# A two-layer model on one core: the weights' stage in two parts, the experts' table sums in one row, and the low table product on GpSimd

## The chip, the cores and the metric

The kernel runs on one core of one Trainium2 chip. The metric is the device time of one execution in microseconds (us), smaller is better. Names of engines: TensorE (PE; its weight loads are PEld), VectorE (DVE), ScalarE (ACT), GpSimd (POOL) and SyncE (SP), which only issues transfers.

## The reference

Two layers work on tokens x of shape [4, 1024, 128]. A vector c per batch entry is turned into six rows of modulation (shift, scale and gate, twice), and each layer has an attention part and a feed-forward part.

```python
mod = (_silu(L0_c) @ L0_wmod).reshape(L0_c.shape[0], 6, 1, -1)
...
h = _layernorm(x, axis=-1) * (1 + ca) + sa
x = x + ga * _L0_attn_ref(h, L0_attn_W_dq, L0_attn_W_uq, L0_attn_W_dkv, L0_attn_W_uk, L0_attn_W_uv, L0_attn_W_o)
h = _layernorm(x, axis=-1) * (1 + cb) + sb
x = x + gb * _L0_ffn_ref(h, L0_ffn_weight, L0_ffn_bias)
...
x = x + ga * _L1_attn_ref(h, L1_attn_wq, L1_attn_wk, L1_attn_wv, L1_attn_wo)
h = _layernorm(x, axis=-1) * (1 + cb) + sb
x = x + gb * _L1_ffn_ref(h, L1_ffn_gamma, L1_ffn_beta, L1_ffn_w_q, L1_ffn_keys, L1_ffn_key_in, L1_ffn_key_out)
```

Layer 0 has causal attention in low-rank form (16 heads) and a linear layer on values rounded to a six-bit grid. Layer 1 has causal attention with rotary positions, and experts chosen by product keys:

```python
sim = jnp.einsum('pbnhd,hkpd->pbnhk', q, keys)
```

For each token and each of 8 heads, two lists of 32 similarities (`sim`) give their 8 best each, the 64 sums of pairs give the 8 best of 1024 experts, and

```python
o = jnp.einsum('bnd,bnhkd->bnhk', inputs, w_down)
o = jax.nn.gelu(o, approximate=False) * jax.nn.softmax(scores, axis=-1)
return jnp.einsum('bnhk,bnhkd->bnd', o, w_up)
```

where `w_down` and `w_up` are the rows of `key_in` and `key_out` (1024 x 128 each) of the chosen experts.

## The kernel before

The program is a row of stages, each its own block, with a barrier of all engines between two.

1. `weights` loads every weight and all of x, and turns what has to be turned. SP's queue carries nine small tables (with c), the four matrices of layer 1's attention (`w1`) and the four parts of `X`; ACT's queue carries `wmod` of both layers, the expert tables `keys`, `kin` (key_in) and `key_out`, then `wq`, `w_f0` and the batch norm's two vectors. PE first waits for `small`, counted over all thirteen tables with `w1`, and later for `loaded`, counted over `wmod`, `X` and all the expert tables. It transposes keys and key_in, multiplies `wmod` for the modulation, and ends with the product of `wq` and the keys that gives `w_sim`. The modulation rows go to memory and back to be spread over the partitions.
2. `blocks` does both layers' attention and layer 0's linear part as one stream of cycles, written out by hand: for every cycle each engine's steps stand in a fixed order. Cycles before 0 make the first projections of q and k, which SP stores to memory in 512-token chunks (`store_part`: 4 transfers of the first 32 rows with `stored_first`, then 4 of the other 96 rows, for q and for k) and loads again as operands of the scores (`load_operands`: `qop` on SP, and for the first quad of heads `kop` on ACT). In cycle -LEAD (-13) SP loads the operands of quad 0 (side 0), then those of the further quads. The first matmul that uses `qop` opens the attention.
3. `expert_input` normalises over the tokens of a batch.
4. `experts` works on 8 chunks w of 512 tokens. DVE finds the best keys (`find_top`: 64 MAX8, then 64 pairs of MATCH_VALUE_LOAD and FIND_INDEX8), adds pairs and picks (`choose`), weighs (`weigh_choice`), multiplies sums by gelu values (`gates`, 8 banks), scales the output (`gate_output`), splits expert numbers in a row and a column part (`split_ids`) and makes tables of ones and zeros (`hot_tables`): `hot_a` (64 rows in 16 groups; DVE makes 10 by comparison, and ACT 6 by an Abs each and one Relu over all six, `near_rows`), and `wts` (16 columns in 4 groups), which is multiplied by the probabilities' high and low halves (two products of 128x4096). PE then adds up, token by token, the outer products of the tables (`sums`, 1024 matmuls of 64x16 in four pairs of banks), so that each expert's weight stands in one place; `dot` makes x times every key_in, ACT takes its gelu, `gates` multiplies the two, and `output` multiplies by key_out. `similar` makes the similarities, `turn_picks` transposes what DVE chose. POOL only adds the result to X.

PE's order in a chunk is: half of the sums, then the similarities of chunk w+2 between the dots of w+1, the other half, `turn_picks(w+1)`, `output(w)`. Before the sums of chunk w it waits for DVE's tables and for ACT's:

```python
pe.wait_ge(hot_ready, w + 1)
pe.wait_ge(rows_ready, w + 1)
```

A window in what follows is the time from the start of one chunk's sums to that of the next.

## Time and profile before

| what | value |
| --- | --- |
| median of 3 runs | 1802.74 us (1800.21 to 1806.05) |
| the profiled execution | 1804.3 us, span 1802.6 us |
| PE busy | 1366.1 us (76% of the span) |
| DVE busy | 1292.1 us (72%) |
| ACT busy | 996.3 us (55%) |
| POOL busy | 491.4 us (27%) |
| `weights` | 0 to 54 us of the span |
| first projections | 54 to 106 us |
| attention and linear | 106 to 1268 us |
| `expert_input` | 1268 to 1285 us |
| `experts` | 1285 to 1802.6 us |

The busy shares are means over stages of different kinds: in the long middle stage PE, DVE and ACT are all dense, in the first 106 us none is for long, and in the last 517 us DVE and PE take turns with waits between. So each stage is read by itself.

### The profile page before, as it was taken

To read this page: it belongs to the slowest core of one execution; us is meant where nothing else is said; L and a number is where in the kernel's file an instruction comes from. 1 tells how busy PE (TensorE), PEld (TensorE's weight loads), DVE (VectorE), ACT (ScalarE), POOL (GpSimd) and SP (SyncE) were. 2 spreads that over 40 slices of the span, in tenths; PEclk is the share of its full clock that TensorE was granted. 3 is DMA by queue.
4 is the path that set the end of the run, shared out by engine and by line. 5 is a ranking of instruction groups with operands and counts; after the bars stand their busy time and mean duration, and the time that the engine had idled before them with its cause. 6 is when DMAs were issued, how large, how long until landed. Compare 5 with 4: busy or idle time off the path is not lost. (4 is left out here: it accounts for less than half of the span.)

```text
span 1802.6 us, 46015 instructions
## 1 busy us (share of the span) xinstructions
PE 1366.1 (76%) x18566; PEld 664.4 (37%) x18566; DVE 1292.1 (72%) x4238; ACT 996.3 (55%) x1708; POOL 491.4 (27%) x923
## 2 busy tenths in 40 slices
PE   3437898888888888888999899997517666767565
PEld 2212333333333323333333333332215455545555
DVE  1147787787787778688777777760896987899881
ACT  0204767666766766666766776666343444435440
POOL 0401433543543454444442342323100000000000
PEclk9657999999999999999999999999657777767776
DMA  5430411410410221220131131100000000000000
GB/s 139 129 114 1 144 44 39 143 33 28 139 49 28 80 82 53 81 80 28 37 130 48 34 130 51 49 8 1 1 1 4 9 9 3 9 9 9 4 10 14
DMA packets 76450, 90.22 MB, mean 50 GB/s; under 512 B 9150, under 2 KB 56583, under 8 KB 75791
## 3 DMA queue, kind: packets, MB, share of 16 engines
q1 hardware_dynamic: 70586, 82.17, 14.0%
q10 hardware_dynamic: 5652, 5.11, 1.1%
q8 instruction: 147, 2.41, 0.5%
q14 instruction: 65, 0.52, 0.1%
HBM read 46.62 MB, written 39.86 MB: 48 GB/s over the span
## 5 line engine op out<-in xcount | busy, mean ns | idle before, releaser
L1104 ACT ACTIVATE probs<-psum 128x512 f32<-128x512 f32 x1152 | 621.9, 596 | 305.6 <-PE psum L1334 302.9
L945 DVE TENSOR_REDUCE neg_two<-psum 128x2 f32<-128x1024 f32 (+3 forms) x480 | 495.5, 1078 | 167.9 <-PE psum L1291 167.2
L1334 PE MATMUL psum<-qop,kop 112*128 112x512 bf16 (+7 forms) x1536 | 360.0, 335 | 13.2 <-ACT probs L1104 12.8
L869 POOL TENSOR_SCALAR_AFFINE_SELECT probs<-probs 128x256 f32<-128x256 f32 (+1 forms) x640 | 230.4, 367 | 382.1 <-ACT probs L1104 368.1
L1354 PE MATMUL psum<-probs,vop 128*32 128x512 f32 (+3 forms) x3072 | 316.9, 508 | 4.1 <-ACT out_sb L1111 3.5
L945 DVE TENSOR_REDUCE neg_max<-psum 128x2 f32<-128x768 f32 (+3 forms) x224 | 194.0, 914 | 107.2 <-PE psum L1291 106.5
L2006 PE MATMUL psum<-x_wts,x_hot_a 64*64 64x16 f16 x8192 | 111.0, 193 | 170.7 <-issue 147.2
L1291 PE MATMUL psum<-kop,qop 48*128 48x512 bf16 (+3 forms) x1536 | 184.7, 341 | 39.4 <-DVE Y L987 17.6
L1334 PEld LDWEIGHTS psum<-qop,kop 112*128 112x128 bf16 (+1 forms) x1536 | 108.9, 98 | 241.8 <-ACT probs L1104 160.7
L1279 PE MATMUL psum<-mask_a,ident 128*128 128x128 bf16 x1024 | 107.2, 226 | 106.4 <-DVE neg_two L945 42.3
L2006 PEld LDWEIGHTS psum<-x_wts,x_hot_a 64*64 64x64 f16 x8192 | 105.3, 142 | 179.3 <-issue 177.2
L1699 POOL TENSOR_TENSOR X<-X,x_yg 128x512 f32<-128x512 f32 x8 | 14.4, 1802 | 500.9 <-DVE x_yg L1884 500.9
L1279 PEld LDWEIGHTS psum<-mask_a,ident 128*128 128x128 bf16 x1024 | 70.5, 100 | 186.7 <-DVE neg_two L945 67.3
L1354 PEld LDWEIGHTS psum<-probs,vop 128*32 128x32 f32 x3072 | 72.8, 109 | 152.7 <-issue 106.2
L1291 PEld LDWEIGHTS psum<-kop,qop 48*128 48x128 bf16 x1536 | 53.3, 96 | 105.0 <-DVE neg_two L945 28.8
L1810 DVE FIND_INDEX8 x_ids<-x_top,x_sim 128x8 uint16<-128x32 f32 x512 | 82.6, 185 | 0.0
L1875 DVE SCALAR_TENSOR_TENSOR x_gel<-psum,x_gel 128x512 f32<-128x512 f32 x64 | 40.5, 684 | 55.3 <-PE psum L2006 55.0
L1714 ACT ACTIVATE x_sim<-psum 128x512 f32<-128x512 f32 x32 | 19.0, 597 | 105.3 <-PE psum L1958 101.2
L1967 PE MATMUL psum<-h_t,key_in_t 128*64 128x256 f32 x512 | 69.7, 422 | 1.4 <-ACT x_gel L1721 1.4
L1734 ACT ACTIVATE x_e<-psum 128x256 f16<-128x256 f32 x8 | 3.1, 384 | 115.0 <-PE psum L1980 115.0
L2020 PE MATMUL psum<-key_out,x_gel 64*128 64x128 f32 x1024 | 62.3, 282 | 1.4 <-DVE x_gel L1875 1.4
L788 POOL TENSOR_TENSOR rstd<-tmp,half 128x8 f32<-128x8 f32 x12 | 19.8, 1653 | 156.2 <-DVE tmp L539 156.2
(222 smaller groups left out, 1718.6 us busy)
## 6 DMA issues: line engine op xcount, KB each, us to landing
q_products<-p_parts SPq DMA_DIRECT2D x28, 384.0 KB, 3.4
k_products<-p_parts SPq DMA_DIRECT2D x28, 384.0 KB, 3.8
qop<-q_products SPq DMA_DIRECT2D x64, 144.0 KB
kop<-k_products SPq DMA_DIRECT2D x62, 144.0 KB
qop<-q_products SPq DMA_DIRECT2D x64, 96.0 KB
kop<-k_products SPq DMA_DIRECT2D x62, 96.0 KB
q_products<-p_parts SPq DMA_DIRECT2D x14, 256.0 KB, 3.8
k_products<-p_parts SPq DMA_DIRECT2D x14, 256.0 KB, 3.9
```

The lines of the kernel that those rows point to most:

```text
L869: nc.gpsimd.affine_select(out=block_of, in_=block_of, compare_op=ALU.is_ge, fill=0.0, base=0, pattern=[[0, block_of.shape[1]], [1, P]], ch ...
L945: ins = nc.vector.tensor_reduce(dst, ring_pair(job)[:, :, at:at + len(pairs) * w] .rearrange("p b (i k) -> p b i k", k=w), AX.X, ALU.max, ...
L1104: nc.scalar.activation(probs[:, n % PBUF, :], score[n % SCORES], ACT.Exp, scale=float(DH) ** -0.5).then_inc(exped, 1)
L1279: nc.tensor.matmul(ring(job, parity)[:, x:x + P], k.ident16[:, :], k.mask_a[:, :], start=first, stop=False, skip_group_check=True)
L1291: last = nc.tensor.matmul(ring(job, parity)[:, at + n * w:at + (n + 1) * w], q[product_rows(h), place(h), t * P:(t + 1) * P], key[product_ ...
L1334: last = nc.tensor.matmul(score[n % SCORES][:, at:at + wide], kop[quad % OPS][rows, place(h), key * P:(key + 1) * P], qop[quad % OPS][rows ...
L1354: last = nc.tensor.matmul(out_ps[32 * h:32 * h + 32, x:x + wide], vop[quad % 2][:, key, h, :], probs[:, n % PBUF, at:at + wide], start=(ke ...
L1810: ins = nc.vector.max_index(out=ids[:, side, l, :], in_max=top[:, side, l, :], in_values=sim[:, n, side, h, :])
L1875: nc.vector.scalar_tensor_tensor(out=at, in0=sum_bank(w, m).rearrange("p (s b) -> p b s", b=EB), scalar=1.0 / SCALE, in1=at, op0=ALU.mult, ...
L1967: ins = nc.tensor.matmul(act_bank(use)[q * EA:(q + 1) * EA, i * COLS:(i + 1) * COLS], k.key_in_t[:, DOT_ROWS * m + i, :], tokens[:, q, :, ...
L2006: ins = nc.tensor.matmul(sum_bank(w, 2 * pair + j)[q * EA:(q + 1) * EA, s * EB:(s + 1) * EB], hot_a[rows, col // NEAR, :, col % NEAR], wts ...
L2020: ins = nc.tensor.matmul(k.bank[Y_BANK + q][:, j * C:(j + 1) * C], gel[w % 2][half, b, j * P:(j + 1) * P], k.key_out[half, b, :], start=(b ...
```

## The change

At the start, the first block loads only what the first projections need: the nine small tables stand alone ahead on SP's queue and c, `wmod` of layer 0 and `w1` on ACT's, PE waits for each by its own semaphore, and only X of the first batch entry is loaded there. Everything for the experts and layer 1's modulation moves to `blocks`: SP issues the loads first of all (`load_experts`, 11 transfers with w_f0 and the two vectors, and X of batch entry 1 behind it: 3.45 MB), and in cycle -LEAD PE turns them (`turn_experts`), ACT takes them out of PSUM (`take_turned`, `take_products`) and POOL bounds the gates (`bound_gates`). The round trip of the modulation rows stands on SP between the operand loads of quads 1 and 2. Of the last chunk's first-phase stores only the 32 first rows stand ahead of the first operand loads.

In the experts, the 1024 matmuls of a chunk's sums stand in a row; the dots of w+1, with the similarities of w+3, follow behind `output(w)`. `near_rows` is gone: DVE makes all 16 groups of `hot_a`, 8 ahead of the 4 groups of the column table (now a table `hot_b` of its own) and 8 behind it. POOL makes the low product from `hot_b` (`weigh_low`), DVE only the high one, and PE waits for both. Half of `find_top` moves ahead of `split_ids`.

```diff
-                for b in range(B):
-                    sp.dma_start(k.X[:, b * TB:(b + 1) * TB, :],
-                                 d["L0_attn_x"][b].rearrange("(n p) c -> p n c", p=P)).then_inc(loaded, 16)
...
+                sp.dma_start(k.X[:, 0:TB, :], d["L0_attn_x"][0].rearrange("(n p) c -> p n c", p=P)).then_inc(k.x_in[0], 16)
...
-                for layer in range(2):
-                    act.dma_start(wmod[:, layer, :], d[f"L{layer}_wmod"]).then_inc(loaded, 16)
...
-                act.dma_start(kin[:, :, :], d["L1_ffn_key_in"].rearrange("(a b) c -> a b c", b=EB)).then_inc(loaded, 16)
...
+                act.dma_start(c8[0:B, :], d["L0_c"]).then_inc(small, 16)
...
+                act.dma_start(k.wmod[:, 0, :], d["L0_wmod"]).then_inc(k.wmod_in[0], 16)
+                for j, name in enumerate(("wq", "wk", "wv", "wo")):
+                    act.dma_start(w1[:, j, :], d[f"L1_attn_{name}"]).then_inc(w1_in, 16)
+                act.dma_start(k.wmod[:, 1, :], d["L1_wmod"]).then_inc(k.wmod_in[1], 16)
...
-                pe.wait_ge(small, 13 * 16)
+                pe.wait_ge(small, 9 * 16)
...
-                pe.wait_ge(loaded, 17 * 16)
...
+                pe.wait_ge(k.wmod_in[0], 16)
...
-                pe.wait_ge(taken, 5)
...
+                pe.wait_ge(w1_in, 4 * 16)
+                for j in range(4):
+                    last = nc.tensor.transpose(pb[2][:, j * P:(j + 1) * P], w1[:, j, :], k.ident[:, :])
...
+                def load_experts():
+                    for side in range(2):
+                        for g in range(2):
...
+                    sp.dma_start(k.kin, d["L1_ffn_key_in"].rearrange("(a b) c -> a b c", b=EB)).then_inc(k.big_in, 16)
+                    sp.dma_start(k.wq, d["L1_ffn_w_q"].rearrange("(s p) c -> p s c", p=P)).then_inc(k.big_in, 16)
+                    for half in range(2):
+                        sp.dma_start(k.key_out[half * EA:(half + 1) * EA, :, :],
+                                     d["L1_ffn_key_out"].rearrange("(a b) c -> a b c", b=EB)).then_inc(k.big_in, 16)
...
+                def spread_rows():
+                    sp.wait_ge(rows_ready, 1)
+                    sp.dma_start(k.rows.rearrange("l b j c -> b l j c"), k.rows_sb[:, :, :, :]).then_inc(rows_out, 16)
+                    sp.wait_ge(rows_out, 16)
...
+                def store_first(u, w):
+                    sp.wait_ge(lo_ready, 2 * u + w + 1)
+                    store_rows(w, slice(0, QH * DH), part_at(0, u), stored_first[w])
+
+                def store_others(u, w):
+                    store_rows(w, slice(QH * DH, C), part_at(0, u), stored[w])
...
-                sp.dma_start(trig[:, :, :], d["trig"]).then_inc(trig_in, 16)
+                load_experts()
+                load_x(1)
...
                         for w in range(2):
-                            if step == s_low(s, w):
+                            if step == s_low(s, w) and s:
                                 store_part(s, u, w)
+                            if step == s_low(s, w) and not s:
+                                store_first(u, w)
+                                if u + 1 < CHUNKS:
...
-                            load(quad, (0, 1))
+                        for w in range(2):
+                            store_others(CHUNKS - 1, w)
+                        load(1, (0, 1))
+                        spread_rows()
+                        load(2, (0, 1))
+                        for b in range(2, B):
+                            load_x(b)
+                        sp.dma_start(trig[:, :, :], d["trig"]).then_inc(trig_in, 16)
...
+                def turn_experts():
+                    pe.wait_ge(k.big_in, 8 * 16)
...
+                                            k.ident[0:EA, 0:EA])
+                    nc.tensor.matmul(out_ps[0:B, :], k.sil[:, 3, 0:B], k.wmod[:, 0, 2 * C:6 * C],
+                                     start=True, stop=True).then_inc(e_turned, 1)
+                    pe.wait_ge(k.wmod_in[1], 16)
+                    pe.wait_ge(e_taken, 1)
```

```diff
+                def weigh_low(w):
+                    pool.wait_ge(hot_b_ready, w + 1)
+                    pool.wait_ge(act_taken, act_uses["p", w] + 1)
+                    nc.gpsimd.tensor_tensor(by_group(wts[:, 1, :, :, :]), by_group(hot_b[:, :, :, :]),
+                                            bcast(flat(p16[:, 1, :, :, :]), 2, GROUPS_B), ALU.mult).then_inc(low_ready, 1)
+
+                weigh_low(0)
                 for w in range(NCH):
+                    if w + 1 < NCH:
+                        weigh_low(w + 1)
...
-                def near_rows(w):
...
                         columns(w + 1)
                         spread_b(w + 1)
-                        near_rows(w + 1)
-                        if w + 3 < NCH:
-                            scale_input(w + 3)
+                        for m in range(DOTS):
+                            if w + 3 < NCH and m < R:
+                                take_similar(w + 3, m)
+                            gelu(w + 1, m)
+                        if w + 4 < NCH:
+                            scale_input(w + 4)
...
+                    def upper(groups):
+                        for g in groups:
+                            nc.vector.tensor_scalar(group(hot_a, g, g + 1), flat(a16[:, :, :, :]), float(EB * SIDE * g),
+                                                    None, ALU.is_equal)
+
+                    upper(range(0, GROUPS_A // 2))
                     dve.wait_ge(b_side, w + 1)
+                    if w:
+                        dve.wait_ge(low_ready, w)
                     for g in range(GROUPS_B):
-                        ins = nc.vector.tensor_scalar(group(wts[:, 0, :, :, :], g, g + 1), flat(b16_side[:, :, :, :]),
+                        ins = nc.vector.tensor_scalar(group(hot_b, g, g + 1), flat(b16_side[:, :, :, :]),
                                                       float(SIDE * g), None, ALU.is_equal)
-                    link(ins)
+                    ins.then_inc(hot_b_ready, 1)
+                    upper(range(GROUPS_A // 2, GROUPS_A))
+                    dve.wait_ge(hot_b_ready, w + 1)
                     dve.wait_ge(act_taken, act_uses["p", w] + 1)
-                    for u in (1, 0):
-                        out, hot = (wts[:, v, :, :, :].rearrange("p x (g i) c -> p x g (i c)", i=SIDE) for v in (u, 0))
-                        ins = nc.vector.tensor_tensor(out, hot, bcast(flat(p16[:, u, :, :, :]), 2, GROUPS_B), ALU.mult)
-                    ins.then_inc(hot_ready, 1)
...
+                    nc.vector.tensor_tensor(by_group(wts[:, 0, :, :, :]), by_group(hot_b[:, :, :, :]),
+                                            bcast(flat(p16[:, 0, :, :, :]), 2, GROUPS_B), ALU.mult).then_inc(hot_ready, 1)
...
-                        choose(w + 1)
+                        add_best(w + 1)
                     gates(w, range(0, BANKS // 2))
                     if more:
+                        find_best()
                         weigh_choice(w + 1)
                     gates(w, range(BANKS // 2, BANKS))
+                    if w + 2 < NCH:
+                        find_top(w + 2, range(0, R // 2))
                     if more:
                         split_ids(w + 1)
                         hot_tables(w + 1)
                     if w + 2 < NCH:
-                        find_top(w + 2, range(R)).then_inc(sim_used, 1)
+                        find_top(w + 2, range(R // 2, R)).then_inc(sim_used, 1)
...
                     pe.wait_ge(hot_ready, w + 1)
-                    pe.wait_ge(rows_ready, w + 1)
-                    sums(w, range(0, PAIRS_OF_BANKS // 2))
-                    if more:
-                        for m in range(DOTS):
-                            if w + 2 < NCH and m < R:
-                                similar(w + 2, m)
-                            dot(w + 1, m)
-                    sums(w, range(PAIRS_OF_BANKS // 2, PAIRS_OF_BANKS))
+                    pe.wait_ge(low_ready, w + 1)
+                    sums(w, range(0, PAIRS_OF_BANKS))
                     if more:
                         turn_picks(w + 1)
                     output(w)
+                    if more:
+                        for m in range(DOTS):
+                            if w + 3 < NCH and m < R:
+                                similar(w + 3, m)
+                            dot(w + 1, m)
```

PE, the last but one chunk before: the sums in two halves around the dots (psum<-h_t,key_in_t), then the picks (x_hit, x_prob), then the output (x_gel).

```order
L2006 MATMUL psum<-x_wts,x_hot_a 64x16 x512
L1967 MATMUL psum<-h_t,key_in_t 64x256 x32
L2006 MATMUL psum<-x_wts,x_hot_a 64x16 x512
L1980 MATMUL psum<-identh,x_hit 64x128 x80
L1991 MATMUL psum<-identh,x_prob 64x128 x8
L2020 MATMUL psum<-key_out,x_gel 128x128 x64
```

The same place of PE now.

```order
L2080 MATMUL psum<-x_wts,x_hot_a 64x16 x1024
L2054 MATMUL psum<-identh,x_hit 64x128 x80
L2065 MATMUL psum<-identh,x_prob 64x128 x8
L2094 MATMUL psum<-key_out,x_gel 128x128 x64
L2041 MATMUL psum<-h_t,key_in_t 64x256 x32
```

The sums stand together, and the dots come last, right ahead of the next chunk's sums.

DVE in a middle chunk before, from the last gates (x_gel) over the split of numbers and the tables to the search of the best keys (x_top, x_ids).

```order
L1875 SCALAR_TENSOR_TENSOR x_gel<-psum,x_gel 128x16x32 x4
L1891 TENSOR_SCALAR x_rounded<-x_e 128x256
L1894 TENSOR_TENSOR x_a<-x_rounded,x_step_a 128x1024
L1899 TENSOR_TENSOR x_b<-x_e,x_a 128x256
L1904 TENSOR_SCALAR x_hot_a<-x_a 128x128x8 x10
L1907 TENSOR_SCALAR x_wts<-x_b_side 128x128x8 x4
L1913 TENSOR_TENSOR x_wts<-x_wts,x_p 128x4096 x2
L1804 MAX x_top<-x_sim 128x8 x64
L1810 MAX_INDEX x_ids<-x_top,x_sim 128x8 x64
```

The same place of DVE now.

```order
L1943 SCALAR_TENSOR_TENSOR x_gel<-psum,x_gel 128x16x32 x4
L1870 MAX x_top<-x_sim 128x8 x32
L1876 MAX_INDEX x_ids<-x_top,x_sim 128x8 x32
L1959 TENSOR_SCALAR x_rounded<-x_e 128x256
L1960 TENSOR_TENSOR x_a<-x_rounded,x_step_a 128x1024
L1965 TENSOR_TENSOR x_b<-x_e,x_a 128x256
L1971 TENSOR_SCALAR x_hot_a<-x_a 128x128x8 x8
L1979 TENSOR_SCALAR x_hot_b<-x_b_side 128x128x8 x4
L1971 TENSOR_SCALAR x_hot_a<-x_a 128x128x8 x8
L1985 TENSOR_TENSOR x_wts<-x_hot_b,x_p 128x4096
L1870 MAX x_top<-x_sim 128x8 x32
L1876 MAX_INDEX x_ids<-x_top,x_sim 128x8 x32
```

Half of the search stands ahead of the split, six more groups and one product less stand in the tables; the second product is POOL's now.

SP, the end of the first projections before: the last stores of k (rows 32, then rows 96) and the first operand loads.

```order
46 L738 DMA k_products<-p_parts1 32x3x512
47 L738 DMA k_products<-p_parts1 32x2x512
48 L738 DMA k_products<-p_parts1 32x3x512
49 L738 DMA k_products<-p_parts1 32x512
50 L738 DMA k_products<-p_parts1 96x3x512
51 L738 DMA k_products<-p_parts1 96x2x512
52 L738 DMA k_products<-p_parts1 96x3x512
53 L738 DMA k_products<-p_parts1 96x512
54 L720 DMA qop0<-q_products 72x1x1024
55 L720 DMA qop0<-q_products 48x1x1024
```

The same place of SP now.

```order
39 L716 DMA k_products<-p_parts1 32x3x512
40 L716 DMA k_products<-p_parts1 32x2x512
41 L716 DMA k_products<-p_parts1 32x3x512
42 L716 DMA k_products<-p_parts1 32x512
43 L665 DMA qop0<-q_products 72x1x1024
44 L665 DMA qop0<-q_products 48x1x1024
45 L665 DMA qop0<-q_products 24x1x1024
```

Four stores of 96 rows have gone from between the last stores of 32 rows and the first operand loads.

## Rows read from the trace of the kernel before

**Rows 1.** Timeline: start us, us, engine, line, operation; in brackets idle before and releaser.

```profile
18.20 0.27 PE L213 MATMUL psum<-ident,c 8*128 8x8 f32 x1 [18.20 <-DMA w<-L_attn_wo]
...
36.44 5.28 PE L244 MATMUL psum<-sil,wmod 128*128 128x4 f32 x24
...
54.04 1.65 DVE L523 BATCH_NORM_STATS2 stats<-X 128x6 f32<-128x128 f32 x8 [0.30 <-PEq L150]
```

**Rows 2.** Stretches: us, PE, PEld, DVE, ACT, POOL busy, PEclk, DMA share, GB/s.

```profile
0.00:54.00 54.00, 23.98 (x101) 17.60 (x101) 10.77 (x39) 1.86 (x3) 1.29 (x10) 0.95 0.51 126
26.40:29.44 3.04, 2.93 (x20) 2.49 (x20) 0.00 (x0) 0.00 (x0) 0.00 (x0) 1.00 0.00 0
36.40:53.10 16.70, 14.65 (x61) 11.24 (x60) 4.48 (x15) 0.00 (x0) 0.00 (x0) 0.86 0.04 10
```

**Rows 3.** SP's DMA queue from 0 to 9 us: packets, MB, share.

```profile
q1 hardware_dynamic: 660, 0.15, 8.3%
```

**Rows 4.** Timeline of the first projections' end.

```profile
89.94 4.87 SPq L738 DMA_DIRECT2D k_products<-p_parts  x8
...
94.93 9.62 SPq L720 DMA_DIRECT2D qop<-q_products  x12
...
106.23 1.04 PE L1279 MATMUL psum<-mask_a,ident 128*128 128x128 bf16 x8 [27.55 <-DMA qop<-q_products]
```

**Rows 5.** Timeline of a middle window of the experts.

```profile
1511.96 3.44 DVE L1904 TENSOR_SCALAR x_hot_a<-x_a 128x1024 f16<-128x1024 f16 x10
...
1516.77 4.50 DVE L1913 TENSOR_TENSOR x_wts<-x_wts,x_p 128x4096 f16<-128x4096 f16 x2
...
1520.08 5.42 ACT L1762 ACTIVATE x_hot_a<-x_hot_a,x_bias 128x6144 f16<-128x6144 f16 x1
1521.18 6.04 DVE L1804 MAX8 x_top<-x_sim 128x8 f32<-128x32 f32 x64
...
1525.60 2.62 PE L2006 MATMUL psum<-x_wts,x_hot_a 64*64 64x16 f16 x182 [8.41 <-issue]
...
1537.57 0.67 DVE L1884 TENSOR_TENSOR x_yg<-psum,gate 128x512 f32<-128x512 f32 x1
...
1542.26 0.09 DVE L1830 MATCH_VALUE_LOAD x_pick<-x_best,x_cand 128x8 f32 x1
```

**Rows 6.** Starts of the sums, the last chunk's end, and stretches (rows 2's columns; second: sums alone).

```profile
1347.90 2.27 PE L2006 MATMUL psum<-x_wts,x_hot_a 64*64 64x16 f16 x157 [21.89 <-ACT x_hot_a L1762]
...
1701.34 2.94 PE L2006 MATMUL psum<-x_wts,x_hot_a 64*64 64x16 f16 x206 [8.43 <-issue]
...
1758.74 2.58 PE L2006 MATMUL psum<-x_wts,x_hot_a 64*64 64x16 f16 x180 [7.36 <-issue]
...
1771.62 1.29 DVE L1875 SCALAR_TENSOR_TENSOR x_gel<-psum,x_gel 128x512 f32<-128x512 f32 x2 [6.41 <-PE psum L2006]
...
1788.22 9.55 PE L2020 MATMUL psum<-key_out,x_gel 64*128 64x128 f32 x128 [1.39 <-DVE x_gel L1875]
...
1465.20:1525.60 60.40, 39.52 (x1314) 30.37 (x1314) 51.12 (x355) 26.37 (x30) 1.98 (x1) 0.70 0.03 7
1406.82:1419.18 12.36, 7.57 (x512) 7.20 (x512) 0.50 0.02 5
```

**Rows 7.** POOL by line and form: busy us, mean ns; idle before.

```profile
L802 POOL TENSOR_TENSOR p_both<-p_both,p_parts 128x512 f32<-128x512 f32 x32 | 37.0, 1157 | 56.1 <-ACT p_parts L1168 55.9
...
L816 POOL TENSOR_TENSOR l_bias_g<-bias_t,mod_t 128x128 f32<-128x128 f32 x4 | 1.8, 457 | 0.0
```

**Rows 8.** Timeline: POOL and DVE at once, in two places.

```profile
395.79 1.27 POOL L849 TENSOR_TENSOR X<-X,l_update 128x512 f32<-128x512 f32 x1
395.99 1.09 DVE L1013 TENSOR_SCALAR l_scale<-l_amax 128x16 f32<-128x16 f32 x1
...
1538.16 1.02 DVE L1818 TENSOR_TENSOR x_cand<-x_top 128x256 f32<-128x256 f32 x4
1538.32 1.98 POOL L1699 TENSOR_TENSOR X<-X,x_yg 128x512 f32<-128x512 f32 x1 [58.44 <-DVE x_yg L1884]
```

More of the change, by code:

```diff
@@ L135, in weights @@
         veff = sb("veff", [L, C])
[L136 to L139 removed]
         small = sem("w_small")
+        w1_in = sem("w_w1_in")
         consts = sem("w_consts")
@@ L305, in _ @@
-                for layer in range(2):
-                    ins = nc.vector.tensor_copy(rows[:, layer, :, :],
-                                                pb[1 + layer][0:B, :].rearrange("p (j c) -> p j c", c=C))
-                ins.then_inc(taken, 1)
-                dve.wait_ge(taken, 5)
-                for j in (0, 3):
-                    g = rows[:, :, j, :]
-                    nc.vector.tensor_scalar(gsign[:, j // 3, :, :], g, 0.0, 2.0, ALU.is_ge, ALU.mult)
-                    link(nc.vector.scalar_tensor_tensor(out=gabs[:, j // 3, :, :], in0=g, scalar=-1.0, in1=g,
-                                                        op0=ALU.mult, op1=ALU.max))
@@ L315, in _ @@
-                link(nc.vector.tensor_scalar(gabs[:, :, :, :], gabs[:, :, :, :], 0.25, None, ALU.max))
-                nc.vector.tensor_scalar(rows[:, :, 2, :], rows[:, :, 2, :], 1.0, None, ALU.add)
-                for j in (0, 3):
-                    ins = nc.vector.scalar_tensor_tensor(out=rows[:, :, j, :], in0=gsign[:, j // 3, :, :], scalar=-1.0,
-                                                         in1=gabs[:, j // 3, :, :], op0=ALU.add, op1=ALU.mult)
-                ins.then_inc(rows_ready, 1)
@@ L1357, in weigh @@
                     last.then_inc(summed, 1)
+                def turn_experts():
+                    pe.wait_ge(k.big_in, 8 * 16)
+                    for g in range(2):
+                        for side in range(2):
+                            at = (2 * g + side) * P
+                            nc.tensor.transpose(score[0][:, at:at + P], k.keys[:, g, side, :], k.ident[:, :])
+                    for b in range(EB):
+                        nc.tensor.transpose(score[1 + b // 8][:, b % 8 * EA:(b % 8 + 1) * EA], k.kin[:, b, :],
+                                            k.ident[0:EA, 0:EA])
[3 more added lines that the diff above has]
+                    pe.wait_ge(e_taken, 1)
+                    for s in range(2 * HS):
+                        side, h = s // HS, s % HS
+                        nc.tensor.matmul(score[0][:, s * NK:(s + 1) * NK], k.wq[:, s, :],
+                                         k.keys_t[:, 2 * (h // 4) + side, (h % 4) * NK:(h % 4 + 1) * NK],
+                                         start=True, stop=True)
+                    nc.tensor.matmul(score[1][0:B, :], k.sil[:, 3, B:2 * B], k.wmod[:, 1, 2 * C:6 * C],
+                                     start=True, stop=True)
+                    for j in range(6):
+                        last = nc.tensor.matmul(score[2][:, j * B:(j + 1) * B], k.wmod[:, 1, j * C:(j + 1) * C],
+                                                k.sil[:, 3, B:2 * B], start=True, stop=True)
+                    last.then_inc(e_turned, 1)
                 def turn_x(s, u):
@@ L1442, in _ @@
                             project_y(b, u)
+                    if cycle == -LEAD:
+                        turn_experts()
+                    if cycle == 0:
+                        pe.wait_ge(e_taken, 2)
                     if c == TURN_CYCLE and -1 <= quad < QUADS - 1:
@@ L1602, in experts @@
     note_turn(0)
+    for n in range(R):
+        note("sim", 2, n)
     for w in range(NCH):
         if w + 1 < NCH:
+            note_turn(w + 1)
             for m in range(DOTS):
-                if w + 2 < NCH and m < R:
-                    note("sim", w + 2, m)
+                if w + 3 < NCH and m < R:
+                    note("sim", w + 3, m)
                 note("dot", w + 1, m)
-            note_turn(w + 1)
     with ExitStack() as ctx:
@@ L1618, in experts @@
         xb = sb("x_xb", [P, CH])
-        sim = sb("x_sim", [P, R, 2, HS, NK])
+        sim = [sb(f"x_sim{i}", [P, R, 2, HS, NK]) for i in range(2)]
         top = sb("x_top", [P, 2, LIST, TOPK])
@@ L1803, in find_top @@
                             for h in range(HS):
-                                ins = nc.vector.max(out=top[:, side, n * HS + h, :], in_=sim[:, n, side, h, :])
+                                ins = nc.vector.max(out=top[:, side, n * HS + h, :], in_=sim[w % 2][:, n, side, h, :])
                     link(ins)
@@ L2031, in _ @@
                 turn_picks(0)
+                for n in range(R):
+                    similar(2, n)
                 for w in range(NCH):
```

272 lines of the change are left out of this document (137 added, 135 removed).

## The prediction

> **What bounds the kernel now.** I read three views: the page's stages for where no engine is dense, then the timeline of each thin stage for what PE or DVE waits for, then one window of the experts engine by engine. The change touches only the two thin stages, so the long middle is taken to shift as a whole: its order on every engine is the same from the first matmul of the attention on.
>
> At the start PE does nothing for 18.20 us, until the last of `w1` lands; its wait counts all thirteen small tables. The first work of `blocks`, DVE's statistics, begins at 54.04 [rows 1]. In those 54 us PE is busy for 23.98; the transposes of the expert tables are 2.93 of them, and the end of the block, products for the modulation and for `w_sim`, 14.65 [rows 2]. Then the first projections run, SP stores and loads them again, and the first score matmul comes at 106.23, 27.55 us after PE's work before it, behind a load of `qop` [rows 4].
>
> In the experts the windows are regular: from 1347.90 to 1701.34 there are six, 58.91 each, and the seventh, to 1758.74, takes 57.40 [rows 6]. In the one shown PE has been idle for 8.41 when the sums start at 1525.60. The reader should look for who ends last: DVE's second product ends at 1516.77 + 4.50 = 1521.27, ACT's Relu at 1520.08 + 5.42 = 1525.50 [rows 5]. So it is ACT's six groups that release PE, 4.3 us behind DVE. But DVE is busy for 51.12 us of a window [rows 6], so only about 8 us can be had before DVE itself is the bound.
>
> **The start.** All small tables, 0.15 MB, have moved on SP's queue by 9 us [rows 3]; w1 behind them made PE wait till 18.20. I start PE at 9.3 (an estimate; between 7 and 12). PE's kept work is 23.98 - 2.93 - 14.65, plus half of the 5.28 of wmod products [rows 1] that layer 0 keeps: 9.0. DVE's copies in between cost about 3.3 more: of its 10.77 in the stretch [rows 2] most belongs to moved work or stands beside PE. The statistics then begin at 9.3 + 9.0 + 3.3 = 21.6, which is 32.4 earlier (29.7 to 34.7 by the bounds of the start).
>
> The new order of stores takes four issues of 96-row stores of k from ahead of the first operand loads. Eight cost 4.87 on SP's queue [rows 4], so four are 2.4; their transfers also stand no longer ahead of the loads. I take 2.7 (0 to 4). Start: -35.1.
>
> What moves behind it must be hidden. PE's `turn_experts` is 2.93 + 14.65 - 2.64 = 14.9 us of PE, in a gap of 27.55. The rows of the old stretches show granted clocks of 1.00 and 0.86; at the lower level of 1.2 GHz it is about 30, and up to 8 us show with a late start. The 3.45 MB of loads need 12 us at some 290 GB/s, or 27 at the mean 126 GB/s of the old start [rows 2]: from 21.6 that ends at 49 at the latest, and the last k stores come at 89.94 - 32.4 = 57.5. ACT's and POOL's new steps of that cycle are small and stand where both wait for operands. SP now waits in `spread_rows` between the loads of quads 1 and 2; behind it are quad 2's operands, X of entries 2 and 3 and `trig`, none needed before quad 2. I cost all this at nothing.
>
> **A window of the experts.** Let S be the start of the sums and D the end of DVE's high product. Each moved part:
> DVE's work is 51.12, plus six groups of `hot_a` at 3.44 / 10 = 0.344, which is 2.06, less one product of 4.50 / 2 = 2.25: 50.93. ACT loses its Abs and Relu and falls off the path.
> After D the order is half of `find_top`, 8.20 (1521.18 to 1537.57, halved), then `gate_output` and the adds of the best, 4.69 (1537.57 to 1542.26) [rows 5], then gates 0 and 1, 1.29. Gates 2 and 3 need the second pair of banks: PE has it 12.88 after S (1771.62 - 1758.74) [rows 6]. From there DVE has 50.93 - 8.20 - 4.69 - 1.29 = 36.75 to D, plus 0.5 for links, with no wait that I can find: the last sums are there 28.1 after S, when DVE has just made the weights, and the picks land during the half of `find_top` ahead of the split.
> POOL's product of 128x4096 stands after the column table, beside DVE's last eight groups and its product. I let it start only at D, for this reason: POOL's add of 512 at 1538.32 took 1.98 where such an add takes 1.27, while four adds of DVE ran from 1538.16 to 1539.18 [rows 8]; it ended 1.1 after them, as if it had begun then. A burst of DVE keeps POOL out.
>
> The trace has no POOL operation on two f16 tables. With two f32 operands 512 elements take 1.27 us [rows 8] and 128 take 0.457 [rows 7]: 2.12 ns each and 0.186 fixed, which makes 8.9 for 4096. With p_parts, bf16 in the code, 512 take 1.157 [rows 7]; on the same fixed part that is 1.90 ns each, 8.0 in all. Two such operands would by the same step give 7.1. I take 8.0 (7.1 to 8.9). Period: 12.88 + 36.75 + 0.5 + 0.3 for hand-offs + 8.0 = 58.4, against 58.91: six times -0.5 is -3.0.
>
> The page "GPSIMD Engine Reference" of the Trainium skill, section "3.1 Elementwise — side-by-side cycle accounting", measures an add of 2048 f32 elements at 4497 ns on GpSimd against 2293 on VectorE, which speaks against the change. That is 2.2 ns an element, and the f32 rows agree with their 2.12. An estimate by that figure is 9.0 us for the product, and the sum below would be 1774.
>
> PE's own path is no bound yet: 58.91 - 8.41 = 50.5, and the sums in a row take 28.09 (1788.22 - 1.39 - 1758.74) where two halves took twice 12.36 [rows 6], so 53.9. The half shown ran at granted 0.50 with PE busy for 7.57 of it: it is not the clock that paces it. In the seventh window no `find_top` half is left, so DVE and POOL need 58.4 - 8.2 = 50.2 and PE's path is the later: 57.40 - 7.36 + 3.4 = 53.4, a gain of 4.0. The last chunk's sums stand in a row in both kernels, so its tail is the same.
> The first sums move too: before, they begin 4.4 behind the start of MAX8 at the end of DVE's products; now 8.3 behind D, and ACT's new takes of sim(2) ahead of `spread_b(0)` cost about 0.6: +4.4.
>
> **Sum**, against the profiled execution's 1804.3 (0.1% over the median): 1804.3 - 35.1 + 4.4 - 3.0 - 4.0 = 1766.6.
>
> **The rivals.**
> POOL goes first. If POOL gets in behind the column table, DVE's groups and product wait the whole 8.0 and the rest of DVE comes after. For it: DVE's 16-element operation at 395.99 took 1.09 while POOL ran from 395.79 to 397.06 [rows 8], more than `gate_output` takes for 512 elements, 0.67 [rows 5]. Then S = D, DVE reaches gates 2 and 3 at 14.2 instead of 12.88, and the period is 59.7: +7.8, total 1774.
> The page "SBUF — State Buffer" of the Trainium skill, section "🔬 SBUF: two separate sides", says that VectorE and GpSimd share a port pair by an exclusive lock held for a whole instruction, and that the loser blocks entirely. Both places of rows 8 agree, 1.98 for 1.27 and the 1.09; which of the two gets it in the tables, no run here shows.
> POOL comes late, the slower side. If the half `find_top` behind D keeps POOL out too, the product starts 8.2 later in seven of the eight chunks. Against it: behind the adds of [rows 8] DVE searched on until 1542.26 [rows 5], and POOL's add was done at 1540.30. Seven times 8.2 is 57.4, total 1824. It decides from a start 5.4 us behind D, or a product of 13.1 us in all eight chunks, since every microsecond counts 7 to 8 times.
> POOL is cheap or runs fully beside DVE. With a start at the column table, 5.0 before D (2.75 for eight groups and 2.25), 3 us are left of it, and PE's path with hand-offs, 54.5, takes over: six times -3.9 and 4 to 5 less at the first sums, total 1739.
> The start gives less. With the expert loads at the old mean rate and `turn_experts` at the lower clock, 8 us come back in front of the attention, 1775; with the loads also holding up the stores by as much, 1784. That the change does nothing there can't be: the two waits at 18.20 and `loaded` are gone.
>
> **How the numbers follow.** My forecast has 0.55, POOL first 0.17, POOL late 0.12, POOL cheap 0.08, the start 0.08. The time is 1766, the likeliest case's own range 1755 to 1775 (8 times 0.9 us of the product to either side, and 2 to 3 us of the start). 1745 to 1788 takes in POOL first and the poorer start as well, and leaves out the late POOL and the cheap one, 0.2. About 0.3%, 5 us, is what a measurement of this kernel tells from no change. Of the late POOL, 0.09 is slower by that, and the rest of it lies between: faster 0.87, same 0.04, slower 0.09.
>
> **What would show it.** PE's first matmul near 9, DVE's statistics near 22, the first score matmul near 71, with `turn_experts` between. In the experts windows near 58.4, PE released by POOL and not by ACT; POOL's products of about 8 us starting where DVE's product ends. DVE's last groups stretched from 0.34 to microseconds would show POOL first; windows near 54.5 with no PE idle the cheap one; near 66 the late one. What would make it wrong is above all the product's size and start, then operand loads that don't come earlier by what the statistics do.

## The result and the profile after

The changed kernel takes 1744.11 us (median of 4, 1740.23 to 1745.85) against 1804.39 for the kernel before in the same runs: the ratio is 0.9665, with a 95% interval of 0.964 to 0.9691. It is 60 us faster. Forecast were 1766, and 1745 at the least, so the direction was right and the size of the gain was not: 60 us came where the sum had 38, so more than a third of the gain was not in it. The profiled execution took 1745.85, with a span of 1744.1.

The start first, in the timeline of the changed kernel (start and length in us; in brackets the idle time and what ended it), and the stretch in which PE does the last part of `turn_experts`, the products for `w_sim` and the modulation (columns as in [rows 2]).

```profile
6.50 0.27 PE L194 MATMUL psum<-ident,c 8*128 8x8 f32 x1 [6.50 <-DMA brow<-L_ffn_bias]
...
18.48 1.65 DVE L462 BATCH_NORM_STATS2 stats<-X 128x6 f32<-128x128 f32 x8 [0.30 <-PEq L154]
...
67.95 1.03 PE L1315 MATMUL psum<-mask_a,ident 128*128 128x128 bf16 x8 [4.47 <-DMA qop<-q_products]
```

```profile
52.02:63.50 11.48, 11.46 (x46) 9.60 (x46) 0.00 (x0) 0.00 (x0) 1.82 (x5) 0.50 0.46 127
```

PE begins at 6.50 instead of 18.20, the statistics at 18.48 instead of 54.04, and the first score matmul comes at 67.95 instead of 106.23 [rows 1, 4]: 38.28 earlier. It still waits for its operands, 4.47 us after PE's last work. So `turn_experts`, though its last part ran at a granted clock of 0.50 (the 1.2 GHz level), lay inside PE's wait to its end: it is over at 63.50, and the wait at 67.95.

Now one window of the experts, in its timeline, with one row of the waits of PE (in all, times, longest; its one time is the first chunk's sums) and POOL's product in all chunks (ns: least, median, most).

```profile
1466.87 1.42 DVE L1979 TENSOR_SCALAR x_hot_b<-x_b_side 128x1024 f16<-128x1024 f16 x4
1468.22 2.77 DVE L1971 TENSOR_SCALAR x_hot_a<-x_a 128x1024 f16<-128x1024 f16 x8
1468.38 11.91 POOL L1768 TENSOR_TENSOR x_wts<-x_hot_b,x_p 128x4096 f16<-128x4096 f16 x1 [41.05 <-DVE x_hot_b L1979]
1470.90 2.28 DVE L1985 TENSOR_TENSOR x_wts<-x_hot_b,x_p 128x4096 f16<-128x4096 f16 x1
...
1480.39 0.78 PE L2080 MATMUL psum<-x_wts,x_hot_a 64*64 64x16 f16 x76 [0.28 <-issue]
```

```profile
PE psum L2080 <- POOL x_wts L1768: 18.8, 1, 18.8
```

```profile
L1768 POOL TENSOR_TENSOR x_wts<-x_hot_b,x_p x8: 11892/11908/11918, 1297.8 to 1689.5; 128x4096 f16<-128x4096 f16 x8
```

The reader should compare three ends: DVE's product is done at 1473.18, POOL's at 1480.29, and PE's sums start at 1480.39. ACT's row of [rows 5] that released PE before is gone, and POOL's stands in its place. In all eight chunks the sums start 0.09 to 0.15 us behind the end of POOL's product. That product has a record of 11.91 us that begins with the end of the column table; DVE's eight groups and its product beside it are about as long as before (0.35 each for 0.34, and 2.28 for 2.25). PE itself had been idle for 0.28 only, so a second chain, PE's dots, ends almost as late here. In the other windows PE is idle for 1.48 to 5.52 before the sums.

The sums of the first, the seventh and the eighth chunk begin at these times; between them stands a row of DVE, the gates of the second pair of banks in the window shown.

```profile
1309.86 2.15 PE L2080 MATMUL psum<-x_wts,x_hot_a 64*64 64x16 f16 x147 [18.78 <-POOL x_wts L1768]
...
1436.12 1.29 DVE L1943 SCALAR_TENSOR_TENSOR x_gel<-psum,x_gel 128x512 f32<-128x512 f32 x2 [5.55 <-PE psum L2080]
...
1651.43 1.74 PE L2080 MATMUL psum<-x_wts,x_hot_a 64*64 64x16 f16 x117 [5.52 <-issue]
...
1701.48 1.69 PE L2080 MATMUL psum<-x_wts,x_hot_a 64*64 64x16 f16 x113 [3.76 <-issue]
```

Six windows from 1309.86 to 1651.43 are 56.93 each, for 58.91 before [rows 6]; the seventh is 50.05 for 57.40. From the last start of sums to the end of the span it is 42.62 for 43.86.

### The profile page after: what moved, and what is told of

The parts are those of the page before. It is cut to its first block and busy times, and to the rows that moved or that the text cites. A ratio compares the mean times of both kernels' runs of the same rounds, so it can differ in the third digit from the quotient of the medians.

```text
span 1744.1 us, 46009 instructions
## 1 busy us (share of the span) xinstructions
PE 1362.1 (78%) x18566; PEld 670.4 (38%) x18566; DVE 1283.6 (74%) x4257; ACT 903.8 (52%) x1662; POOL 595.3 (34%) x940
## 5 line engine op out<-in xcount | busy, mean ns | idle before, releaser
L2080 PE MATMUL psum<-x_wts,x_hot_a 64*64 64x16 f16 x8192 | 118.1, 197 | 137.0 <-issue 118.2
L1768 POOL TENSOR_TENSOR x_wts<-x_hot_b,x_p 128x4096 f16<-128x4096 f16 x8 | 95.3, 11907 | 339.5 <-DVE x_hot_b L1979 339.5
L2080 PEld LDWEIGHTS psum<-x_wts,x_hot_a 64*64 64x64 f16 x8192 | 112.4, 149 | 146.0 <-issue 146.0
L2041 PE MATMUL psum<-h_t,key_in_t 128*64 128x256 f32 x512 | 65.5, 405 | 9.6 <-ACT x_gel L1799 9.6
L2094 PEld LDWEIGHTS psum<-key_out,x_gel 64*128 64x128 f32 x1024 | 60.2, 194 | 2.3 <-DVE x_gel L1943 1.5
L791 POOL TENSOR_TENSOR p_both<-p_both,p_parts 128x512 f32<-128x512 f32 x32 | 37.0, 1157 | 56.3 <-ACT p_parts L1202 56.3
```

The costliest lines, as they stand in the source:

```text
L1768: nc.gpsimd.tensor_tensor(by_group(wts[:, 1, :, :, :]), by_group(hot_b[:, :, :, :]), bcast(flat(p16[:, 1, :, :, :]), 2, GROUPS_B), ALU.mul ...
L2041: ins = nc.tensor.matmul(act_bank(use)[q * EA:(q + 1) * EA, i * COLS:(i + 1) * COLS], k.key_in_t[:, DOT_ROWS * m + i, :], tokens[:, q, :, ...
L2080: ins = nc.tensor.matmul(sum_bank(w, 2 * pair + j)[q * EA:(q + 1) * EA, s * EB:(s + 1) * EB], hot_a[rows, col // NEAR, :, col % NEAR], wts ...
L2094: ins = nc.tensor.matmul(k.bank[Y_BANK + q][:, j * C:(j + 1) * C], gel[w % 2][half, b, j * P:(j + 1) * P], k.key_out[half, b, :], start=(b ...
```

## The experiments

A window is again the time between two starts of sums; means are over the first six.

**Each part alone.** The changed file with the experts of before, and the file of before with the changed experts; the edit is the whole function, of which two lines stand for it.

```diff
-                    sums(w, range(0, PAIRS_OF_BANKS))
+                    sums(w, range(0, PAIRS_OF_BANKS // 2))
```

> The weights' stage of the changed kernel with the experts of before. If the two parts add up, all of the 38.3 us by which the first score matmul came earlier is kept: 1804.4 - 38.3 = 1766 (1763.6 if the further 2.5 us that the trace of the change shows inside the later attention belong to the start too, and not to chance). Rival: part of it is given back at the experts' start, then over 1770.

```diff
-                    sums(w, range(0, PAIRS_OF_BANKS // 2))
+                    sums(w, range(0, PAIRS_OF_BANKS))
```

> The weights' stage of before with the experts of the changed kernel. If the parts add up, 1804.4 - 20 = 1784 (1782 to 1787): first sums 2.7 us later, six windows of 56.9 for 58.9, the seventh of 50.0 for 57.4, and the tail 1.2 shorter. Rival: the experts' windows depend on what the start left behind, then the windows differ from 56.9 by more than 1 us.

Measured: 1768.10 and 1787.80 us, 0.9773 (0.974 to 0.9806) and 0.9891 (0.986 to 0.9921) of the kernel before, 1808.24 in those runs. That is 40.1 and 20.4 less, 60.5 together, against 60.3 of both at once. The parts add up, and two thirds of the gain are the start's. Both times lie above what was worked out (1766, and 1784 with 1787 at the most), but so does the kernel before in those runs, by 3.9. The windows of the changed experts are 57.05 behind the old start too. Which of the experts' other moves (the sums in a row, ACT's groups to DVE, the search in halves) brings how much was not tested.

**Where POOL's product stands.** It waits for DVE's product instead of the column table.

```diff
-                    pool.wait_ge(hot_b_ready, w + 1)
+                    pool.wait_ge(hot_ready, w + 1)
```

> The changed kernel with POOL's product started behind DVE's product, where the prediction had put it. If 11.9 us is the product's own length, the sums start 12.0 us behind DVE's product instead of 7.2, windows are 61.7, and the time is 1744 + 8 x 4.8 = 1782. Rival: DVE's table work beside it had stretched it from 8: then it takes 8.0 here, windows are 58 and the time is about 1753.

Measured: 1748.88 us (0.9675, 0.9646 to 0.9705), and windows of 57.35, 0.4 more than with the early start. The record of the product tells why; first all chunks, then one, with DVE beside it, then the last chunk, behind which DVE has next to nothing to do.

```profile
L1768 POOL TENSOR_TENSOR x_wts<-x_hot_b,x_p x8: 7224/7244/7252, 1303.5 to 1697.7; 128x4096 f16<-128x4096 f16 x8
```

```profile
1472.71 2.28 DVE L1985 TENSOR_TENSOR x_wts<-x_hot_b,x_p 128x4096 f16<-128x4096 f16 x1
1474.91 3.06 DVE L1870 MAX8 x_top<-x_sim 128x8 f32<-128x32 f32 x32
1475.07 7.25 POOL L1768 TENSOR_TENSOR x_wts<-x_hot_b,x_p 128x4096 f16<-128x4096 f16 x1 [45.92 <-DVE x_wts L1985]
```

```profile
1697.53 0.67 DVE L1952 TENSOR_TENSOR x_yg<-psum,gate 128x512 f32<-128x512 f32 x1
1697.68 7.24 POOL L1768 TENSOR_TENSOR x_wts<-x_hot_b,x_p 128x4096 f16<-128x4096 f16 x1 [39.23 <-DVE x_wts L1985]
```

The rival held, with a product still shorter than its 8.0, and my first reading, 11.9 us of the product's own, fell. The product takes 7.24 beside DVE's search, and as much with DVE idle. The other 4.67 of 11.91 lie in the time in which DVE's eight groups and product ran (4.89 from the end of the column table at 1468.29 to 1473.18). Starting POOL 5 us earlier had bought next to nothing.

**Which of the two goes first.** Two kernels deal out the search of the best keys anew, so that POOL's product meets other work of DVE. In the first two of four tiles stand behind the column table.

```diff
                     ins.then_inc(hot_b_ready, 1)
+                    if search:
+                        find_top(w + 1, search)
...
-                        hot_tables(w + 1)
+                        hot_tables(w + 1, (1, 2) if w + 2 < NCH else ())
```

> The changed kernel with the search of the best keys dealt out otherwise: one of the four tiles ahead of the split, two behind the column table, where POOL's product begins, and one behind the products. If DVE's table work and product keep POOL out (its product took 11.9 us beside them and 7.24 behind them), POOL is alone beside the search now, takes 7.2 to 7.3, and is done before DVE's last eight groups; the sums start 0.1 to 0.3 us behind DVE's product, windows are about 53.8, and the time is about 1744 - 6 x 3.1 - 3 = 1722. Rival: the product takes 11.9 whatever DVE does in the first 5 us (its earlier length came from what stands behind D): then it ends with DVE's product and windows are 54 to 55, but the record of POOL shows 11.9.

In the second it is one tile.

```diff
-                        hot_tables(w + 1, (1, 2) if w + 2 < NCH else ())
+                        hot_tables(w + 1, (1,) if w + 2 < NCH else ())
```

> As search_between, with one tile of search (4.1 us) behind the column table and two behind the products, so that POOL's product is under way when DVE's groups come. If POOL once begun holds the port, the first group of DVE stretches from 0.42 to about 3.5 us and POOL takes 7.2. If DVE goes ahead and POOL waits, the groups stay at 0.42 and POOL takes 7.24 + 4.9 = 12.1. Time about 1740 to 1746 either way.

Measured: 1728.04 us (0.957, 0.9554 to 0.9587), and 1731.19 in a single run. In the first, POOL's product is 7.25 in every chunk that has a search, 11.91 in the last, which has none, and the windows are 53.77, as expected; the median is 6 above what I had worked out, with runs from 1723.59 to 1730.59. The second was expected at 1740 to 1746 and came out 9 below that, with windows of 54.23; what it was built for, the order of the two engines, can be read all the same. First one window, then the groups of `hot_a` over the whole run (ns: least, median, most; a single record overlaps the next, so that eight take less than eight times its length).

```profile
1405.93 1.42 DVE L1979 TENSOR_SCALAR x_hot_b<-x_b_side 128x1024 f16<-128x1024 f16 x4
1407.43 7.24 POOL L1768 TENSOR_TENSOR x_wts<-x_hot_b,x_p 128x4096 f16<-128x4096 f16 x1 [31.35 <-DVE x_hot_b L1979]
...
1411.48 5.82 DVE L1971 TENSOR_SCALAR x_hot_a<-x_a 128x1024 f16<-128x1024 f16 x8
```

```profile
L1971 DVE TENSOR_SCALAR x_hot_a<-x_a x128: 410/415/3493, 1293.9 to 1677.2; 128x1024 f16<-128x1024 f16 x128
```

POOL runs from 1407.43 to 1414.67, untouched by the search. DVE's groups come at 1411.48 while it runs, and the first of them takes 3.48 us for 0.42 (3.49 at the most over the run): eight groups 5.82 for 2.77. So with these operations whichever of the two begins first works on, and the other waits inside its own record; a row of DVE's groups without a gap, as in the changed kernel, lets POOL in only behind its end.

**POOL's product at all.** DVE makes both products, POOL none.

```diff
-                weigh_low(0)
...
+                    nc.vector.tensor_tensor(by_group(wts[:, 1, :, :, :]), by_group(hot_b[:, :, :, :]),
+                                            bcast(flat(p16[:, 1, :, :, :]), 2, GROUPS_B), ALU.mult).then_inc(low_ready, 1)
```

> The changed kernel with both table products on DVE again (2.28 us each) and none on POOL. Theory one, POOL's product of 11.9 us sets the windows: without it the sums start 2.6 us after the point that they wait for instead of 7.2, DVE becomes the bound with some 53.6 us a window, and the time falls to about 1744 - 4.8 - 6 x 3 - 3 = 1718. Theory two, PE's dots, which stand behind ACT's spread of the columns, end almost as late as POOL (0.3 to 3.1 us ahead of the sums): then windows are 54 to 56.5 and the time 1722 to 1737. Rival: the product on POOL relieves DVE and its loss makes windows longer than 57, 1745 or more.

Measured: 1722.24 us (0.9541, 0.9504 to 0.9577), 22 us less than the changed kernel. Windows are 53.91 and the seventh is 46.64. PE's order is as in theory two, its time and windows at or just below the lower edge of what that theory gave. The rows show the last dots, DVE's second product and the sums of one window, and then PE's waits for ACT, summed over all windows.

```profile
1464.53 4.65 PE L2034 MATMUL psum<-h_t,key_in_t 128*64 128x256 f32 x40
1465.02 2.29 DVE L1978 TENSOR_TENSOR x_wts<-x_hot_b,x_p 128x4096 f16<-128x4096 f16 x1
...
1469.10 1.06 PE L2073 MATMUL psum<-x_wts,x_hot_a 64*64 64x16 f16 x111
```

```profile
PE psum L2034 <- ACT x_gel L1790: 7.1, 6, 3.4
PE psum L2025 <- ACT x_sim L1783: 5.1, 4, 2.4
```

DVE is ready at 1467.31; PE goes from its last dot at 1469.18 straight to the sums, and ACT's takes and gelus had held the dots for 12.2 us in all. Of the change's parts in the experts this one, by itself, cost time: 1722.24 without it, 1744.11 with it, or 0.9541 and 0.9665 of the kernel before, with intervals that don't meet.

**Stores.** The last chunk's stores of 96 rows stand ahead of the first operand loads again.

```diff
                                 store_first(u, w)
-                                if u + 1 < CHUNKS:
-                                    store_others(u, w)
+                                store_others(u, w)
...
-                        for w in range(2):
-                            store_others(CHUNKS - 1, w)
```

> The changed kernel with the last chunk's stores of 96 rows back ahead of the first operand loads. If the order of stores is worth what the prediction gave it, the first score matmul stands 2.7 us further behind the statistics (52.2 instead of 49.5) and the time is 1747. Rival: the transfers of the experts' tables, not the stores, set the first loads, and nothing moves.

Measured: 1751.02 in a single run, for 1747 expected; single runs of the changed kernel go from 1740.23 to 1745.85, which is more than that order is worth. So the trace decides: its first score matmul and its statistics.

```profile
70.47 1.03 PE L1312 MATMUL psum<-mask_a,ident 128*128 128x128 bf16 x8 [7.31 <-DMA qop<-q_products]
```

```profile
18.28 1.64 DVE L462 BATCH_NORM_STATS2 stats<-X 128x6 f32<-128x128 f32 x8 [0.30 <-PEq L154]
```

They are 52.19 apart, for 49.47 in the changed kernel: 2.72, as the prediction had it (2.7). In the nine kernels with the changed order this distance is 48.98 to 50.32, so one profile tells the step, but not its second digit.

**Towards a better kernel.** With `search_between` as a base, gates 0 and 1 go ahead of the search of the picks; then also a small gelu on ACT ahead of the picks' columns, so that the table load stands there; then DVE makes the low product of the last chunk, whose tables have no search beside them.

```diff
-                    gates(w, range(0, BANKS // 2))
+                    gates(w, range(0, 2))
                     if more:
                         find_best()
+                    gates(w, range(2, BANKS // 2))
+                    if more:
                         weigh_choice(w + 1)
```

> search_between with gates 0 and 1 ahead of the search of the picks, and without the early gelu. If DVE's idle time before gates 2 and 3 was all that held the windows at 53.8, they are 52.2 as with both moves and the time is 1716. If the waits of PE's dots for ACT's table load count too, windows are 53 to 53.5 and the time 1722.

```diff
                         exp(w + 1)
+                        nc.scalar.activation(warm[:, :], bias[:, :], ACT.Gelu)
                         columns(w + 1)
```

> search_between with two further moves: gates 0 and 1 ahead of the search of the picks, so that DVE does not idle before gates 2 and 3, and a small gelu on ACT ahead of the picks' columns, so that the table for gelu is loaded before the dots. If DVE's busy time (51.4 us and some 0.5 of links) is the bound then, windows are 52 and the time is about 1710. If PE's path is (53.5 with its waits for ACT, 51.5 without), it is 1710 to 1720. Rival: PE's path is bound by its own work, windows stay at 53.8, 1722.

```diff
                 def weigh_low(w):
+                    if w == NCH - 1:
+                        return
...
+                    if w == NCH - 1:
+                        nc.vector.tensor_tensor(by_group(wts[:, 1, :, :, :]), by_group(hot_b[:, :, :, :]),
+                                                bcast(flat(p16[:, 1, :, :, :]), 2, GROUPS_B), ALU.mult).then_inc(low_ready, 1)
```

> search_gates_warm with the last chunk's low product on DVE, since no search stands there and POOL waited behind DVE's groups (11.91 us). As dve_both showed 46.6 for the seventh window and search_gates_warm 49.5, the time falls by about 3 us, to 1713. Rival: PE's path of the seventh window is the later one (its last work ended 3.15 us ahead of the sums), then the same.

Measured: 1718.39 (0.9508, 0.9489 to 0.9527), 1715.79 (0.9508, 0.9486 to 0.953) and 1714.30 (0.9495, 0.9477 to 0.9512). The windows are 52.62, 52.19 and 52.56; the seventh is 50.11, 49.53 and 46.23. `search_gates_warm` was built before `search_gates`, which tells its two moves apart and lies between the two cases expected for it. The gates' move is worth about 1.2 us a window, by one profile of each kernel. With the early gelu PE's waits for ACT, 2.6 us in all with the gates alone, are gone from its list, but whether that shortens the whole can't be told from 2.6 us between two sets of runs. The last edit takes 3.3 from the seventh window, and the medians differ by 1.5, which is within the runs' spread. The last kernel has the lowest median, 92 us below the kernel before and 30 below the changed one; that it beats the one before it is not shown.

## Why the prediction was wrong

The causes were mostly the ones named: the start pays most, ACT's release of PE goes, and POOL's takes its place. But the sum was 20.8 us too high, against the profiled execution of 1745.85. The failed step is the size of the terms, above all the period of 58.4, measured as 56.93: its product of 8.0 took 7.24, and its gates at 12.88 came at 12.50. All the terms that missed did so in one direction. The likeliest case's range, 1755 to 1775, had been built from the product and the start alone, and the wide one, from 1745, ended 0.9 us above the median. Of the 20.8, 3.4 (the middle and the tail) I read as chance between executions; 17.4 are terms.

**The start: -38.3, not -35.1.** I had PE begin at 9.3, from the 9 us by which all small tables had moved; it began at 6.50 (6.31 to 7.33 in the ten kernels with this start). That is 2.8 of the 3.2. The kept chain from there to the statistics was 11.98 for 12.3, and the stores 2.72 for 2.7. The row of 0 to 9 us showed that the tables had moved by then, not when; in the kernel before 0.13 of the 0.15 MB had moved by 6 us. PE's start lies at my lower bound of 7, not at 9.3. What I costed at nothing did cost nothing, with 4.47 us to spare.

**The middle: -2.2, not 0.** Up to 600 us the steps that I compared, POOL's adds to X, keep their distance of 38.26 to 38.29 us to before, and then it grows. From the first score matmul to the first search of the experts it was 1182.8 before and 1180.6 after. In the ten kernels with the changed start, whose code there is the same or differs only in the stores ahead of it, this stretch took from 1177.5 (`search_gates_warm`) to 1183.9 us (`last_on_dve`), without order in what was edited; and `experts_only`, which has the start and the middle of before, took 1180.3. I read it as chance between executions; one profile can't size a sum to better than that.

**The first sums: +2.4, not +4.4** from the first search on. The distance from DVE's product to the sums is 7.2 instead of 8.3. The other 0.9 can't be laid to one step; that the 0.6 for ACT's takes was hidden is likely, but not shown.

**Six windows: 56.93, not 58.4**, 8.9 us in all and the largest miss. I had 12.88 + 36.75 + 0.5 + 0.3 + 8.0. Measured in the window shown are 12.50 to the gates (1436.12 - 1423.62), 37.06 from there to the end of DVE's product at 1473.18, and 7.21 to the sums; so 1.1 of the 1.7 missed there are the product and its hand-off. The product, 8.0 with bounds of 7.1 and 8.9, is 7.24: the step from one 16-bit operand to two, which gave the bound of 7.1, was the better reading. (The figure for an f32 add in the Trainium skill, "GPSIMD Engine Reference", section "3.1 Elementwise — side-by-side cycle accounting", gave an estimate of 9.0; this product of f16 tables took 7.24.) That POOL would not get in before DVE's product was done held, though its record begins 4.8 us earlier, which I had not foreseen. The rivals fall: POOL did not go first, was not late, and did not run fully beside DVE.

**The seventh window: 50.05, not 53.4**, 3.3 us. I had POOL at 50.2 and PE's path of 53.4 above it. POOL's chain is the later one, and its 50.2 is right by luck. The gates came 0.4 earlier and the sums follow DVE's product 1.1 sooner than I had, but in between DVE waits 1.50 for the picks (`x_e`), which no half of `find_top` covers here; that wait was not in the prediction.

```profile
1683.39 0.29 DVE L1959 TENSOR_SCALAR x_rounded<-x_e 128x256 f32<-128x256 f16 x1 [1.50 <-ACT x_e L1812]
```

PE's path was 46.3 (1697.72, the end of the dots, from 1651.43), 7.1 shorter than I had. Of that, 2.1 are the dots: behind the output, dots without similarities take 7.30 at a granted clock of 1.00 (the 2.4 GHz level), where in the old place between the sums they took 9.39 at 0.77. PE comes to them from the output at 1.00 now, and came from sums at 0.50 before. Further 1.6 are a wait of PE for DVE's gates between dots and second sums, which the new order does not have, 1.7 the picks (4.62 for 6.33), 0.9 the output (7.34 for 8.28) and 0.8 the sums (27.03 for 27.8). The dots, before and after, and between them the wait:

```profile
1713.24:1722.63 9.39, 9.39 (x69) 5.12 (x64) 9.32 (x102) 4.18 (x7) 1.98 (x1) 0.77 0.10 31
```

```profile
1724.26 1.32 PE L2006 MATMUL psum<-x_wts,x_hot_a 64*64 64x16 f16 x142 [1.62 <-DVE x_gel L1875]
```

```profile
1690.42:1697.72 7.30, 7.30 (x66) 3.97 (x64) 4.46 (x7) 4.20 (x7) 7.30 (x1) 1.00 0.00 0
```

**The tail: -1.2, not 0.** The last sums took 27.07 for 28.09, at a granted clock of 0.50 in both. `start_only`, which has the experts of before, ends 42.64 behind its last start of sums, as the changed kernel does (42.62), where the kernel before took 43.86. So I read this as chance too.

Together 3.2 + 2.2 + 2.0 + 8.9 + 3.3 + 1.2 is 20.8. What the prediction lacked beside sizes is the question whether POOL's part is worth having at all: its own PE path of 53.9 and DVE's busy time with both products (50.93 + 2.25) stood there, both below the 58.4 that it found with POOL. `dve_both` runs at 53.91. That this is the 53.9 of the prediction to the second digit is luck: its windows go from 52.18 to 56.18 and hold waits for ACT that the 53.9 did not have.

## What to carry to other kernels

Before work is moved off a busy engine, compare two times: the chain with the work moved, and the busy time of the old engine with the work kept. Here the first was 58.4 by the prediction and the second about 53, with PE's path at 53.9. If the two engines keep each other out, as DVE and POOL do here in the table work, count the moved work from the end of the work that keeps it out, and place it beside work that does not: the same product's record was 4.7 us shorter beside a search. And where every term of a sum is a cautious reading, the terms err together, so the range has to reach further than the errors of two of them.

## What the runs showed of the hardware

A GpSimd product of 128x4096 f16 took 7.24 us beside VectorE's MAX8 and FIND_INDEX8 (`pool_at_d`), as long as with VectorE idle in the last chunk, and had a record of 11.91 beside its f16 comparisons and product: the wait stands inside the record, as busy time. The other way round, one comparison of 0.42 us became 3.48 (`search_short`). The Trainium skill, "SBUF — State Buffer", section "🔬 SBUF: two separate sides", says that the engine that starts first holds the shared ports for the whole instruction. `search_short` agrees, with POOL's 7.24 unstretched and DVE's 3.48 ended 0.29 behind it. The 11.91 shows in addition that VectorE went ahead over nine instructions in a row: in all eight chunks of the changed kernel POOL's product ends 7.09 to 7.12 us behind the last of the nine.
